# Mixing the experts' outputs: three fp32r products of split operands in place of one f32 product

**Profiler page.** One profiled execution on the slowest core, in us unless ns is written; L12 is line 12 of the kernel. 1 busy time (PEld: TensorE's weight loads), 2 busy tenths in 40 slices (PEclk: granted clock), 3 DMA queues, 4 the chain that ended last, 5 costly groups with the idle time before them and its releaser, 6 DMA issues. The chain is left out here.

```text
span 4376.5 us, 85520 instructions
## 1 busy us (share of the span) xinstructions
PE 3868.7 (88%) x26448; PEld 2736.9 (63%) x26448; DVE 2814.0 (64%) x5176; ACT 1888.5 (43%) x3625; POOL 1384.8 (32%) x1724
## 2 busy tenths in 40 slices
PE   8959999999956999979989989999787875999998
PEld 5534444444423666669988877887566664677776
DVE  7968877777624555424434445665567675788887
ACT  4527777777733444336441113444232322333333
POOL 5532222222201332300000002221454543677776
PEclk9969999999978999989999999999899998999999
DMA  6874555544221232222227753444433332111111
GB/s 216 281 184 82 90 90 88 87 80 84 55 80 72 98 116 99 81 86 105 87 95 242 239 184 123 143 143 135 130 101 95 104 99 59 39 56 54 53 53 51
DMA packets 399195, 476.79 MB, mean 109 GB/s; under 512 B 91793, under 2 KB 302353, under 8 KB 397906
## 3 DMA queue, kind: packets, MB, share of 16 engines
q1 hardware_dynamic: 396754, 464.82, 37.9%
q0 software_dynamic: 2176, 8.39, 0.6%
HBM read 269.60 MB, written 201.88 MB: 108 GB/s over the span
## 5 line engine op out<-in xcount | busy, mean ns | idle before, releaser
L706 ACT ACTIVATE at_pt<-at_st 128x512 f32<-128x512 f32 x1152 | 625.4, 596 | 219.0 <-PE at_st L621 204.6
L743 DVE TENSOR_REDUCE at_parts<-at_sm 128x8 f32<-128x1024 f32 x320 | 390.4, 1220 | 154.8 <-PE at_sm L604 100.9
L573 POOL TENSOR_SCALAR_AFFINE_SELECT at_pt<-at_pt 128x256 f32<-128x256 f32 x512 | 198.9, 406 | 720.6 <-ACT at_pt L706 720.6
L621 PEld LDWEIGHTS at_st<-at_qs,at_ks 64*128 64x128 f32 x1536 | 134.9, 191 | 380.4 <-ACT at_pt L706 335.2
L621 PE MATMUL at_st<-at_qs,at_ks 64*128 64x512 f32 (+3 forms) x1536 | 294.8, 421 | 77.5 <-ACT at_pt L706 52.8
L741 DVE TENSOR_REDUCE at_parts<-at_sm 128x2 f32<-128x1024 f32 x256 | 312.6, 1221 | 32.2 <-PE at_sm L597 28.5
L638 PE MATMUL at_o<-at_pt,at_vs 128*32 128x512 f32 (+3 forms) x3072 | 327.8, 515 | 0.7 <-ACT at_nmt L695 0.4
L597 PE MATMUL at_sm<-at_ks,at_qs 48*128 48x128 f32 (+3 forms) x2304 | 275.3, 327 | 42.8 <-DMA at_ks<-s_qk_parts 28.2
L910 POOL TENSOR_TENSOR di_lg<-di_lg,di_mb 128x1024 f32<-128x1024 f32 x64 | 162.3, 2575 | 455.2 <-ACT di_mb L1032 455.2
L2135 DVE SCALAR_TENSOR_TENSOR rt_acc<-rt_p_r,rt_gt,rt_acc 128x256 f32<-128x256 f32 x512 | 247.1, 483 | 83.1 <-PE rt_p_r L2006 69.2
L597 PEld LDWEIGHTS at_sm<-at_ks,at_qs 48*128 48x128 f32 x2304 | 199.8, 202 | 89.0 <-DVE at_parts L743 42.9
(11 more groups left out here) (232 smaller groups left out, 8404.4 us busy)
## 6 DMA issues: line engine op xcount, KB each, us to landing
s_qk_parts<-pr_part_t SPq DMA_DIRECT2D x64, 512.0 KB, 5.0
s_ec_t<-di_ect SPq DMA_DIRECT2D x64, 512.0 KB, 2.6
mx_ect<-s_ec_t SPq DMA_DIRECT2D x64, 512.0 KB, 3.6
at_qs<-s_qk_parts SPq DMA_DIRECT2D x192, 128.0 KB, 4.3
at_ks<-s_qk_parts SPq DMA_DIRECT2D x192, 128.0 KB, 7.0
s_o_t<-at_ot SPq DMA_DIRECT2D x64, 256.0 KB, 2.3
mx_ot<-s_o_t SPq DMA_DIRECT2D x64, 256.0 KB, 3.8
s_v<-pm_vp SPq DMA_DIRECT2D x64, 256.0 KB, 2.3
```

The lines of the kernel that those rows point to most:

```text
L621: mm = pe.matmul(st[(2 * n + par) % 3][:, at:at + w], ks[u][half(par, 64), r, j * P:j * P + P], qs[u][half(par, 64), r, q0:q0 + w], start= ...
L706: ac.activation(pt[n % NP][:, par], st[(2 * n + par) % 3][:, :], ACT.Exp, scale=DH ** -0.5) \
L743: ve.tensor_reduce(to[:, :, at:at + 3 * step_of + 1:step_of], sm[m % 2][:, :, :].rearrange("p a (x n) -> p a x n", n=P), AX.X, ALU.max).th ...
```

**Timings so far.**

| | before |
|---|---|
| median of 3 runs | 4383.23 us (4376.25 to 4396.19) |
| the profiled execution, its own time | 4378.12 us |
| span of the profiled execution | 4376.5 us |
| mean granted clock of TensorE, as a share of full speed | 0.951 |
| the mixing products L1393, first and last start | 2293.1 us, 2611.6 us |
| busy in 2450 to 2530 us: TensorE, VectorE, ScalarE | 80.00, 39.03, 11.46 us |
| granted clock, DMA share, GB/s in 2450 to 2530 us | 1.00, 0.75, 236 |

**Reference program.**

```python
def _L0_ffn_ref(x, norm_gamma, slot_norm_gamma, slot_embeds, w1, b1, w2, b2):
    ...
    logits = jnp.einsum('bnd,esd->bnes', xn, sn)
    dispatch = jax.nn.softmax(logits, axis=1)
    b, n, e, s = logits.shape
    combine = jax.nn.softmax(logits.reshape(b, n, e * s), axis=-1)
    ...
    eo = jnp.einsum('besh,ehd->besd', h, w2) + b2[None, :, None, :]
    eo = eo.reshape(b, e * s, DIM)
    out = jnp.einsum('bmd,bnm->bnd', eo, combine)
    return out
...
x = L0_attn_x
xn = _layernorm(x, axis=-1)
s = _L0_attn_ref(xn, L0_attn_Wq, L0_attn_Wk, L0_attn_Wv, L0_attn_Wo)
g = _silu(_L0_ffn_ref(xn, ...))
x = x + s * g
```

**Patch.** Both operands of the mixing product are split into a high part, which is the f32 value copied to fp32r, and a low part, which is the difference in fp32r. Each f32 product becomes three fp32r products (high by high, high by low, low by high) that add up in the same PSUM tile; 258 columns move, the last one zeros. ScalarE makes the high parts: `ecr[:, u, 0]` of each tile (128x1024) and `eor[:, v, 0]` of each batch (128x2064). VectorE makes the low parts of the same sizes. The lags change so that these steps run ahead of the mixing: on TensorE 6, 7, 8 in place of 1, 2, 3, and correspondingly on ScalarE and VectorE. The buffer `ect` is now free once its low part is made, and `eos` once the low part of the batch is made.

```diff
@@ -1295,8 +1295,10 @@
         x_n = x.rearrange("b (i p) d -> (b i) p d", p=P)
         ident = ph.sb("ident", [P, P])
         wo = ph.sb("wo", [P, 2, D])
-        eos = ph.sb("eos", [P, 2 * E, D + 1])
+        eos = ph.sb("eos", [P, 2, E, D + 2])
+        eor = ph.sb("eor", [P, 2, 2, E, D + 2], F32R)
         ect = ph.sb("ect", [P, 4, E, P])
+        ecr = ph.sb("ecr", [P, 2, 2, E, P], F32R)
         ot = ph.sb("ot", [P, 4, G, P])
         xt = ph.sb("xt", [P, 8, D])
         rden = ph.sb("rden", [P, 2, H])
@@ -1315,10 +1317,14 @@
         const_in = ph.sem("const_in")
         ones_set = ph.sem("ones_set")
         passed = ph.sem("passed")
+        eo_hi = ph.event("eo_hi")
+        eo_lo = ph.event("eo_lo")
+        ec_hi = ph.event("ec_hi", credit=8)
+        ec_lo = ph.event("ec_lo", credit=8)
         sig = lambda name, unit=1: ph.event(name, unit, credit=8)
         eo_in = ph.event("eo_in", 16, credit=0)
         tile_in = [sig(f"tile_in{u}", 16 * 3) for u in range(4)]
-        mixed = ph.event("mixed", credit=TILES + 1)
+        mixed = ph.event("mixed", credit=3 * TILES)
         o_turned = sig("o_turned")
         o_rec = sig("o_rec")
         o_ready = sig("o_ready")
@@ -1343,7 +1349,7 @@
 
             def load(t, b, i):
                 u = i % 4
-                sp.wait_ge(*mixed(t - 3))
+                sp.wait_ge(*ec_lo(t - 3))
                 sp.dma_start(ect[:, u], ec_t[t]).then_inc(tile_in[u].sem, 16)
                 sp.wait_ge(*o_turned(t - 3))
                 sp.dma_start(ot[:, u], o_t[b, :, :, i].rearrange("g p t -> p g t")).then_inc(tile_in[u].sem, 16)
@@ -1360,16 +1366,17 @@
 
         @block.gpsimd
         def _(gp):
-            gp.memset(eos[:, :, D:D + 1], 1.0).then_inc(ones_set, 1)
+            gp.memset(eos[:, :, :, D:D + 1], 1.0).then_inc(ones_set, 1)
+            gp.memset(eos[:, :, :, D + 1:D + 2], 0.0).then_inc(ones_set, 1)
             for v in range(2):
-                gp.dma_start(eos[:, v * E:v * E + E, 0:D], eo[v].rearrange("e p d -> p e d")).then_inc(eo_in.sem, 16)
+                gp.dma_start(eos[:, v, :, 0:D], eo[v].rearrange("e p d -> p e d")).then_inc(eo_in.sem, 16)
                 gp.wait_ge(*eo_in(v + 1))
             with gp.Fori(0, B // 2 - 1) as pair:
                 b = pair * 2
                 for v in range(2):
-                    gp.wait_ge(*mixed(b * TILES + (v + 1) * TILES))
+                    gp.wait_ge(*eo_lo(b + v + 1))
                     gp.sem_inc(passed, 1)
-                    gp.dma_start(eos[:, v * E:v * E + E, 0:D], eo[b + v + 2].rearrange("e p d -> p e d")) \
+                    gp.dma_start(eos[:, v, :, 0:D], eo[b + v + 2].rearrange("e p d -> p e d")) \
                         .then_inc(eo_in.sem, 16)
                     gp.wait_ge(*eo_in(b + v + 3))
                     gp.sem_inc(passed, 1)
@@ -1377,7 +1384,6 @@
         @block.tensor
         def _(pe):
             pe.wait_ge(const_in, 32)
-            pe.wait_ge(ones_set, 1)
 
             def turn_and_mix(t, b, i):
                 u = i % 2
@@ -1386,12 +1392,14 @@
                 for g in range(G):
                     mm = pe.transpose(pt[u][:, g * G:g * G + G].rearrange("p h d -> p (h d)"), ot[:, i % 4, g], ident[:, :])
                 mm.then_inc(o_turned.sem, 1)
-                pe.wait_ge(*eo_in(b + 1))
+                pe.wait_ge(*eo_lo(b + 1))
+                pe.wait_ge(*ec_lo(t + 1))
                 pe.wait_ge(*ff_done(t - 1))
-                first = (b % 2) * E
                 for m in range(E):
-                    mm = pe.matmul(pc[u][:, 0:D + 1], ect[:, i % 4, m], eos[:, bass.ds(first + m, 1)].rearrange("p a d -> p (a d)"),
-                                   start=m == 0, stop=m == E - 1)
+                    for n, (p, q) in enumerate(((0, 0), (0, 1), (1, 0))):
+                        mm = pe.matmul(pc[u][:, 0:D + 2], ecr[:, u, p, m],
+                                       eor[:, bass.ds(b % 2, 1), q, m].rearrange("p a d -> p (a d)"),
+                                       start=m == 0 and n == 0, stop=m == E - 1 and n == 2)
                 mm.then_inc(mixed.sem, 1)
 
             def turn_back(t, b, i):
@@ -1410,10 +1418,26 @@
                     mm = pe.matmul(pw[u][:, 0:D], ont[:, u, c], wo[:, c], start=c == 0, stop=c == 1)
                 mm.then_inc(projected.sem, 1)
 
-            staggered(pe, ALL, [(3, project), (2, turn_back), (1, turn_and_mix)], TILES)
+            staggered(pe, ALL, [(8, project), (7, turn_back), (6, turn_and_mix)], TILES)
 
         @block.scalar
         def _(ac):
+            ac.wait_ge(ones_set, 2)
+
+            def eo_keep_hi(t, b, i):
+                if i == 0:
+                    ac.wait_ge(*eo_in(b + 1))
+                    ac.wait_ge(*mixed(b * TILES - TILES))
+                    v = bass.ds(b % 2, 1)
+                    ac.activation(eor[:, v, 0].rearrange("p a e d -> p (a e) d"), eos[:, v].rearrange("p a e d -> p (a e) d"),
+                                  ACT.Copy).then_inc(eo_hi.sem, 1)
+
+            def ec_keep_hi(t, b, i):
+                u = i % 2
+                ac.wait_ge(*tile_in[i % 4](quarter(b, i) + 1))
+                ac.wait_ge(*mixed(t - 1))
+                ac.activation(ecr[:, u, 0], ect[:, i % 4], ACT.Copy).then_inc(ec_hi.sem, 1)
+
             def copies(t, b, i):
                 u = i % 2
                 ac.wait_ge(*ff_done(t + 1))
@@ -1423,10 +1447,24 @@
                 ac.wait_ge(*projected(t - 1))
                 ac.activation(ont[:, u], pn[u][:, :, :], ACT.Copy).then_inc(on_copied.sem, 1)
 
-            staggered(ac, ALL, [(2, copies)], TILES)
+            staggered(ac, ALL, [(0, eo_keep_hi), (5, ec_keep_hi), (7, copies)], TILES)
 
         @block.vector
         def _(ve):
+            ve.wait_ge(ones_set, 2)
+
+            def eo_keep_lo(t, b, i):
+                if i == 0:
+                    v = bass.ds(b % 2, 1)
+                    ve.wait_ge(*eo_hi(b + 1))
+                    ve.tensor_tensor(eor[:, v, 1].rearrange("p a e d -> p (a e) d"), eos[:, v].rearrange("p a e d -> p (a e) d"),
+                                     eor[:, v, 0].rearrange("p a e d -> p (a e) d"), ALU.subtract).then_inc(eo_lo.sem, 1)
+
+            def ec_keep_lo(t, b, i):
+                u = i % 2
+                ve.wait_ge(*ec_hi(t + 1))
+                ve.tensor_tensor(ecr[:, u, 1], ect[:, i % 4], ecr[:, u, 0], ALU.subtract).then_inc(ec_lo.sem, 1)
+
             def divide(t, b, i):
                 u = i % 2
                 ve.wait_ge(*o_turned(t + 1))
@@ -1453,7 +1491,7 @@
                 ve.wait_ge(*stored[i % 4](quarter(b, i)))
                 ve.tensor_tensor(xo[:, i % 4], sg[:, :], xt[:, i], ALU.add).then_inc(x_done.sem, 1)
 
-            staggered(ve, ALL, [(3, gate_step), (1, divide)], TILES)
+            staggered(ve, ALL, [(0, eo_keep_lo), (8, gate_step), (5, ec_keep_lo), (6, divide)], TILES)
 
 
 SEG = 64
```

**Effect.** Run time went down by 0.58%.

| | before | after |
|---|---|---|
| median of 7 runs | 4382.05 us (4376.25 to 4396.19) | 4356.03 us (4342.40 to 4366.41) |
| ratio, 95% interval | | 0.9942 (0.9923 to 0.9961) |
| the profiled execution, span | 4376.5 us | 4360.2 us |
| mean granted clock over the span | 0.951 | 0.947 |
| the mixing stage, from GpSimd's first memset of `eos` to the next stage's first transpose `pm_p_tq` | 2282.0 to 2651.5: 369.5 us | 2291.5 to 2638.3: 346.8 us |

The kernel is 26 us faster, 0.58%. In the two traces the mixing stage is 22.7 us shorter. This stretch also holds the start of the next stage, which is the same code in both. The rest of the program is the same code too, and it moves by itself: attention, from its first product to that of the next stage, took 968.3 us at a granted clock of 0.92 in the trace of before and 983.3 us at 0.90 in the one of after.

A forecast was written before the change was run, and what follows sets the result against it. TensorE was taken to bound the mixing stage: -32 us from shorter tiles, +8 for the batches' low parts, +3 for the later start, about -21 us, giving 4362 us, 8 times in 10 within 4346 to 4388 us.

The forecast's parts named there:

- The gain of a tile: Mixing stage: a tile falls from 5.00 to 4.5 us, 0.5 us less for each of 64 tiles, 31 to 33 us.
- The rate of the fp32r products: Mixing on TensorE: 24 fp32r products, 256-column ones coming every 0.121 us, take about 2.9 us a tile instead of 3.38.
- the unchanged products: TensorE's products of a tile other than the mixing: 1.62 us a tile.
- VectorE's list: VectorE, end of a mixing to divided attention output: 2.8 us becomes 4.0 with the low part, fitting in 4.5 us.
- The batch's low part: VectorE, once per batch: 2064 columns, 2.3 us, make the next transpose wait about 1.1 us, seven times, costing 8 us.
- The start of the stage: First mixing starts about 3 us later, since the first batch's parts are made behind its load.
- Products that come only every 0.21 us: Strongest way to slower: 24 products take 5.1 us, a tile 6.7, kernel about 4490 us; slower in all had chance 0.14.
- VectorE's list as the bound: Milder way to a slower kernel: VectorE's round is only half a microsecond shorter than TensorE's; slower in all had chance 0.14.

**Why the prediction was right.**

The forecast was 4362 us, 21 us less than before, within 4346 to 4388; the measured median is 4356.03 us, 26 us less than the 4382.05 us of before. **The main cause: TensorE bounds the mixing stage, and 24 fp32r products of 258 columns take 2.87 us a tile where eight f32 products of 257 took 3.38 us; with the neighbouring products a tile fell from 5.00 to 4.40 us, 64 tiles one behind the other.** With the f32 products put back, while the parts were still made and the lags kept, a tile took 4.99 us and the kernel 1.0014 (0.9997 to 1.0031) of its old time. The mechanism of the gain was forecast as it happened. The gain of a tile and the cost of the batches' low parts were both put too small; these misses have opposite signs, so a part of the closeness of the total is luck.

- **The rate of the fp32r products** was forecast from the stage before this one, where such products with 256 columns came every 0.121 us. Here 24 of them take 2.87 us, 0.120 us each. An f32 product of 257 columns costs 3.38 / 8 = 0.42 us, and three fp32r ones 0.36 us, a ratio of 0.85. In the trace an f32 product appears as two matmuls, 0.211 us apart at full granted clock. The Trainium skill, in "FP8 and Floating Point Precision", section "TensorE Precision Notes", says that a true FP32 product makes four passes through the array. The trace shows two records and not four; by cost an f32 product is 0.42 / 0.120 = 3.5 fp32r ones. By passes alone, three for four, the ratio would be 0.75; measured is 0.85, and the measurement decides.
- **The gain of a tile was put too small.** The forecast was 0.5 us, 31 to 33 us in all. A tile lost 0.60 us, 38 us over the 63 rounds. The mis-sized term is the unchanged products, carried over at 1.62 us: counted from weight load to weight load they took 2445.14 - 2443.62 = 1.52 us. By the starts of their matmuls they went from 1.51 to 1.44 us. Why they got shorter was not tested.
- **VectorE's list** was forecast at 4.0 us, under TensorE's round, and so free. It was 3.80 us, and VectorE still waited 0.6 to 0.7 us a tile for the mixing. Its 1024-column low part took 1.22 us, as interpolated (1.23). How near this bound is was shown with the third product left out: TensorE's work fell to 3.43 us, but the tile only to 3.6 to 3.7 us, since VectorE's list then set the pace.
- **The batch's low part was put too cheap.** It was forecast to make the transpose back wait 1.1 us, seven times, 8 us. It waited seven times, six times 1.3 us and once 2.0 us, 9.7 us in all, and the seven rounds were 11.3 us longer than the others. The forecast started each such round with VectorE on time; in the first of the seven VectorE had waited 1.08 us for ScalarE's high part of the batch, and in the others it sat idle 0.3 us before the low part. With the same work cut into four pieces of 0.68 us, one a tile, six of the waits were gone and one of 0.41 us was left, the stage was 9.2 us shorter, and the kernel took 0.9913 (0.9886 to 0.9940) of the time of before.
- **The start of the stage** was forecast 3 us later. The first mixing began 13.4 us after the stage's first memset, against 10.9 us. It also ran slower: at a granted clock of 0.51 (1.2 GHz) its 24 products took 5.2 us in place of 2.9, where the first mixing of before ran at 0.74 on average and took 4.6 us. The clock was at full again for the second. To the end of the first mixing the change costs 3.0 us (18.8 against 15.8 us after the memset). The size was right in this trace, but a part of it was the clock, which the forecast had not named. The size is also one draw: the first mixing comes 5.5 to 5.8 us after the first load of `eos` has landed, as the parts are made one behind the other, and in the four variants of the changed kernel that load landed later, so that their first mixing began 14.7 to 16.1 us after the memset.
- **The rival forecasts fell.** Products that come only every 0.21 us, for being short and addressed by a register, would have made the kernel 4490 us; they came every 0.120 us with the address from a register in all but the first and last rounds. VectorE's list as the bound came true only with the third product left out.

Summed over the one pair of traces: -37.8 for 63 rounds, + 11.3 for the batches' low parts, + 3.0 to the end of the first mixing, or -23.5 us. The stage shows -22.7 us. The medians differ by 26.0 us, and the interval of their ratio reaches from 17 to 34 us less. So the 3 us between the stage and the medians isn't resolved: executions of the changed kernel alone differ by up to 24 us.

**What to carry to other kernels.**

Where TensorE bounds a stage with f32 products, three fp32r products of split operands take 0.85 of the time at about 257 columns; the gain exists only while the engines that make the parts have room in each round, and here VectorE's room shrank from 2.34 us to between 0.6 and 0.7 us a tile. Work that comes once in several rounds and is longer than that room stalls the bound engine even if it fits on average; cut it into pieces that fit one round. Before such work is moved to GpSimd, look at which VectorE operations beside it read two inputs from SBUF.

**What the runs showed of the hardware.**

- With the low parts of the batches moved from VectorE to GpSimd the kernel took 0.9948 (0.9926 to 0.9970) of the time of before, nothing less than with them on VectorE. While GpSimd ran one `tensor_tensor` on SBUF operands (4.61 us, 128x2064), a VectorE `tensor_tensor` with both inputs in SBUF took 3.58 us in place of 0.42 and ended 0.3 us after GpSimd did, and so in all seven cases (3.38 to 3.67 us); a `tensor_scalar` that read PSUM took its usual 0.49 us in the same time. The Trainium skill says in "Advanced Engine Details and Errata", section "GPSIMD Details", that GpSimd shares a read and a write interface with VectorE and conflicts with its instructions that have two SBUF inputs; the trace agrees, and shows the cost as the wait for the whole rest of GpSimd's operation.
- GpSimd's 4.61 us for that subtraction compares with 2.31 us on VectorE.
- A wait of TensorE can cost more than its length, by the clock. In the changed kernel the granted clock was 1.00 after each of the seven waits at a change of batch (1.3 to 2.0 us). With the low parts on GpSimd it was 0.51 after one of seven waits (1.5 to 2.0 us), and that round took 1.5 us more than its neighbours; with the third product left out it was 0.52 to 0.60 after two of six waits of 2.4 us, and those rounds took 7.5 and 7.6 us in place of 6.0 to 6.1.
- The runs of the changed kernel spread from 4342.40 to 4366.41 us, and the mean granted clock goes with them: 0.952 at 4342.40 us, 0.945 at 4366.41 us. Attention, untouched by the change, was 15 us longer in the trace where its granted clock was 0.90 and not 0.92. A change of 20 us can't be read from one pair of executions; a stage's own length can.
